# Attention steps with exponentials biased by the negated maximum, staging without a copy, and another TensorE order

### What is the reference?

```python
qkv = x @ Wqkv.T + bqkv
scores = jnp.einsum('bhqd,bhkd->bhqk', q, k) * (1.0 / np.sqrt(hd))
att = jax.nn.softmax(scores, axis=-1)
o = jnp.einsum('bhqk,bhkd->bhqd', att, v)
y = _layer_norm(x + (o @ Wo.T + bo), g1, be1)
idx = jnp.argmax(y @ Wg.T, axis=-1)          # the expert of each token
# then a mixture of experts on y, and a second layer norm
```

### Which lines change?

VectorE no longer writes shifted scores; it negates the maximum, and ScalarE takes eight exponentials of 128x128 out of PSUM, one per head and tile, with the negated maximum as a bias per partition; the semaphore counts twice per step, after heads 0 and 1 and after heads 2 and 3. The oT copy moves from ScalarE to VectorE. GpSimd writes the layer norm's result directly into the staged scatter row, and ScalarE's copy into it goes. On TensorE the transposes of the probabilities come in two halves around the output projection, then the transposes of y, the values of the next item, the ranks, and the logits. VectorE does the copy of the logits and the ranks after the copy of the values, and the choice of the last item's expert one step earlier.

```diff
@@ GpSimd
-                    wait_if(pool, s_yt, i, 1, -1)
-                    wait_if(pool, s_ys, i, 2, -2)
-                    nc.gpsimd.tensor_tensor(yq[:], ym[:], be1b[:].unsqueeze(1).to_broadcast([P, G, DM]),
-                                            ALU.add).then_inc(s_y, 1)
+                    if i >= 5:
+                        pool.wait_ge(s_sc4[(k + 3) % U], scattered(q - (k < 1)))
+                    nc.gpsimd.tensor_tensor(yst[:, (k + 3) % U, :, 0:DM], ym[:],
+                                            be1b[:].unsqueeze(1).to_broadcast([P, G, DM]), ALU.add).then_inc(s_y, 1)
@@ ScalarE
                 if first:
-                    act.wait_ge(s_sh, i + 1)
+                    act.wait_ge(s_nm, i + 1)
                     wait_if(act, s_pt, i, 1, 0)
-                    nc.scalar.activation(pr[:], sh[:], ACT.Exp).then_inc(s_ex, 1)
-                if second:
-                    act.wait_ge(s_ot, i)
-                    wait_if(act, s_po, i, 1, -1)
-                    nc.scalar.copy(oT[:], pO[:, 0:T]).then_inc(s_otc, 1)
+                    for hd in range(NH):
+                        for g in range(G):
+                            c = slice(g * P, (g + 1) * P)
+                            ex = nc.scalar.activation(pr[:, hd, c], pS[:, hd, 0, c], ACT.Exp, bias=nmx[:, hd, g:g + 1])
+                        if hd % 2:
+                            ex.then_inc(s_ex, 1)
+                if ahead:
+                    qk_copy(i + 1)
                 if third:
                     act.wait_ge(s_yt, i - 1)
                     wait_if(act, s_l, i, 1, -2)
                     nc.scalar.copy(yT[:], pB[:, 0:T]).then_inc(s_ytc, 1)
-                if ahead:
-                    qk_copy(i + 1)
-                if third:
-                    if i >= 6:
-                        act.wait_ge(s_sc4[(k + 2) % U], scattered(q - (k < 2)))
-                    nc.scalar.copy(yst[:, (k + 2) % U, :, 0:DM], yq[:]).then_inc(s_ys, 1)
...
@@ VectorE
-                    wait_if(dve, s_ex, i, 1, 0)
-                    nc.vector.tensor_tensor(sh[:].rearrange("p h (g k) -> p h g k", g=G), view,
-                                            mx[:].unsqueeze(3).to_broadcast([P, NH, G, P]), ALU.subtract).then_inc(s_sh, 1)
+                    wait_if(dve, s_ex, i, 2, 0)
+                    nc.vector.tensor_scalar(nmx[:], mx[:], -1.0, None, ALU.mult).then_inc(s_nm, 1)
...
+                    dve.wait_ge(s_ot, i)
+                    wait_if(dve, s_po, i, 1, -1)
+                    nc.vector.tensor_copy(oT[:], pO[:, 0:T]).then_inc(s_otc, 1)
-                if fourth:
+                if 3 <= i < NQ + 2:
                     expert_of(i - 1, (k + 1) % 2)
...
@@ TensorE
                     for g in range(G):
                         mm = nc.tensor.transpose(pO[:, g * P:(g + 1) * P], on[:, g], ident[:])
                     mm.then_inc(s_ot, 1)
+                if first:
+                    pe.wait_ge(s_ex, 2 * i + 1)
+                    for hd in range(2):
+                        for g in range(G):
+                            nc.tensor.transpose(pS[:, hd, 1, g * P:(g + 1) * P], pr[:, hd, g * P:(g + 1) * P], ident[:])
                 if second:
                     pe.wait_ge(s_otc, i)
                     for g in range(G):
                         c = slice(g * P, (g + 1) * P)
                         mm = nc.tensor.matmul(pO[:, c], oT[:, c], wT[:, 3], start=True, stop=True)
                     mm.then_inc(s_po, 1)
+                if first:
+                    pe.wait_ge(s_ex, 2 * i + 2)
+                    for hd in range(2, NH):
+                        for g in range(G):
+                            mm = nc.tensor.transpose(pS[:, hd, 1, g * P:(g + 1) * P], pr[:, hd, g * P:(g + 1) * P], ident[:])
+                    mm.then_inc(s_pt, 1)
+                if third:
+                    pe.wait_ge(s_y, i - 1)
+                    for g in range(G):
+                        mm = nc.tensor.transpose(pB[:, g * P:(g + 1) * P], yst[:, (k + 2) % U, g, 0:DM], ident[:])
+                    mm.then_inc(s_yt, 1)
+                if ahead:
+                    values(i + 1)
...
                 if third:
                     pe.wait_ge(s_ytc, i - 1)
                     for g in range(G):
                         mm = nc.tensor.matmul(pV[:, T + g * E:T + (g + 1) * E], yT[:, g * P:(g + 1) * P], wgT[:], start=True,
                                               stop=True)
                     mm.then_inc(s_l, 1)
-                if first:
-                    pe.wait_ge(s_ex, i + 1)
-                    for h in range(NH):
-                        for g in range(G):
-                            mm = nc.tensor.transpose(pS[:, h, 1, g * P:(g + 1) * P], pr[:, h, g * P:(g + 1) * P], ident[:])
-                    mm.then_inc(s_pt, 1)
-                if ahead:
-                    values(i + 1)
```

More of the change, by code:

```diff
@@ L900, in build_attention @@
         mx = sb("a_mx", [P, NH, G])
-        sh = sb("a_sh", [P, NH, T])
+        nmx = sb("a_nmx", [P, NH, G])
         pr = sb("a_pr", [P, NH, T])
@@ L913, in build_attention @@
         ym = sb("a_ym", [P, G, DM])
-        yq = sb("a_yq", [P, G, DM])
         yT = sb("a_yT", [P, T])
@@ L962, in build_attention @@
         s_mx = sem("a_max_ready")
-        s_sh = sem("a_shifted")
+        s_nm = sem("a_max_negated")
         s_ex = sem("a_exp_ready")
@@ L1107, in step @@
                 if fourth:
-                    pool.wait_ge(s_ys, 2 * i - 4)
+                    pool.wait_ge(s_ys, i - 2)
+                    pool.wait_ge(s_y, i - 2)
                     pool.wait_ge(s_xr, i - 2)
@@ L1165, in step @@
                     nc.scalar.copy(yT[:], pB[:, 0:T]).then_inc(s_ytc, 1)
-                if ahead:
-                    qk_copy(i + 1)
-                if third:
-                    if i >= 6:
-                        act.wait_ge(s_sc4[(k + 2) % U], scattered(q - (k < 2)))
-                    nc.scalar.copy(yst[:, (k + 2) % U, :, 0:DM], yq[:]).then_inc(s_ys, 1)
-                    nc.scalar.copy(yst[:, (k + 2) % U, :, 2 * DM:2 * DM + 1],
-                                   tok[:, bass.ds((i - 2) * G, G)].unsqueeze(2)).then_inc(s_ys, 1)
                 if first:
@@ L1177, in step @@
                     nc.scalar.copy(prT[:, 0:2], pS[:, 0:2, 1]).then_inc(s_pta, 1)
+                if third:
+                    if i >= 6:
+                        act.wait_ge(s_sc4[(k + 2) % U], scattered(q - (k < 2)))
+                    nc.scalar.copy(yst[:, (k + 2) % U, :, 2 * DM:2 * DM + 1],
+                                   tok[:, bass.ds((i - 2) * G, G)].unsqueeze(2)).then_inc(s_ys, 1)
             steps(act, step)
@@ L1270, in step @@
                                             xb[:, 1 - k % 2].rearrange("p g d -> p (g d)"), ALU.add).then_inc(s_out, 1)
[L1271 to L1276, removed]
                 if first:
@@ L1290, in step @@
                     nc.vector.tensor_scalar(ve[:], mv[:, :, 1], EPS, None, ALU.add).then_inc(s_ve, 1)
+                if third:
+                    dve.wait_ge(s_l, i - 1)
                 if first and not is_last(i):
                     v_copy(i + 1, 1 - k % 2)
+                if third:
+                    nc.vector.tensor_copy(lg[:, k % 2],
+                                          pV[:, T:T + G * E].rearrange("p (g e) -> p g e", g=G)).then_inc(s_lc, 1)
+                if i == NQ + 1:
+                    expert_of(i, k % 2)
                 if fourth:
+                    ranks_of(i)
                     place_of(i, k, q)
@@ L1363, in values @@
             def values(i):
-                wait_if(pe, s_lc, i, 1, -2)
-                wait_if(pe, s_r4, i, 5, -18)
+                wait_if(pe, s_vc, i, 1, 0)
+                wait_if(pe, s_lc, i, 1, -3)
+                wait_if(pe, s_r4, i, 5, -23)
                 for g in range(G):
@@ L1421, in step @@
                     mm.then_inc(s_ot, 1)
-                if third:
-                    pe.wait_ge(s_y, i - 1)
-                    for g in range(G):
-                        mm = nc.tensor.transpose(pB[:, g * P:(g + 1) * P], yq[:, g], ident[:])
-                    mm.then_inc(s_yt, 1)
-                if first:
[L1428 to L1432, removed]
+                if first:
+                    pe.wait_ge(s_ex, 2 * i + 1)
+                    for hd in range(2):
+                        for g in range(G):
+                            nc.tensor.transpose(pS[:, hd, 1, g * P:(g + 1) * P], pr[:, hd, g * P:(g + 1) * P], ident[:])
                 if second:
@@ L1438, in step @@
                     mm.then_inc(s_po, 1)
+                if first:
[4 more added lines that the diff above has]
+                    mm.then_inc(s_pt, 1)
+                if third:
+                    pe.wait_ge(s_y, i - 1)
[4 more added lines that the diff above has]
+                    values(i + 1)
+                if third:
+                    if first:
+                        pe.wait_ge(s_vc, i + 1)
```

(7 more changed lines are left out.)

### Where does the old version spend its time?

How to read it: one execution, slowest core, us unless ns; L and a number is a source line. 1 busy time by engine, 2 the same in 40 slices (tenths; PEclk the granted TensorE clock), 3 DMA queues, 4 the chain that set the end, 5 groups by cost and what they waited for, 6 DMA issues and landing times. The chain is left out here.

```text
span 891.8 us, 12166 instructions
## 1 busy us (share of the span) xinstructions
PE 651.6 (73%) x2817; PEld 393.5 (44%) x2817; DVE 700.3 (79%) x1370; ACT 423.7 (48%) x832; POOL 634.6 (71%) x446
## 2 busy tenths in 40 slices
PE   3577796896986886868958666478888883399860
PEld 1332343333334323325423233267777772398760
DVE  4599999999989999999999993157777766077772
ACT  1757465573583573664655432143343320267751
POOL 3769799798797896996997993414555556047785
PEclk9888798997998999988989988599888865599985
DMA  6424444453343444442443500221112401567620
GB/s 167 167 96 145 141 141 145 125 170 144 108 155 128 153 144 134 129 168 101 153 144 123 170 26 15 54 62 49 60 63 72 130 25 66 195 215 235 202 98 19
DMA packets 60324, 107.90 MB, mean 121 GB/s; under 512 B 12824, under 2 KB 34662, under 8 KB 60274
## 3 DMA queue, kind: packets, MB, share of 16 engines
q1 hardware_dynamic: 56882, 100.43, 34.8%
q0 software_dynamic: 2816, 6.37, 2.0%
q10 hardware_dynamic: 576, 0.53, 0.2%
HBM read 83.00 MB, written 11.63 MB: 106 GB/s over the span
## 5 line engine op out<-in xcount | busy, mean ns | idle before, releaser
L348 POOL TENSOR_TENSOR hc<-hb,cR 128x1024 f32<-128x1024 f32 x128 | 299.9, 2353 | 58.6 <-DVE hb L620 55.7
L735 PE MATMUL pY<-hc,ident 128*128 128x512 f32 x512 | 259.3, 647 | 49.4 <-POOL hc L348 45.4
L456 ACT ACTIVATE pA<-delta,aneg 128x512 f32 (+1 forms) x256 | 173.8, 690 | 166.5 <-DVE hb L620 155.1
L735 PEld LDWEIGHTS pY<-hc,ident 128*128 128x128 f32 x512 | 100.9, 205 | 200.6 <-issue 117.8
L620 DVE TENSOR_TENSOR_SCAN hb<-pA,bt 128x512 f32<-128x512 f32 x144 | 167.2, 1202 | 0.4
L620 DVE TENSOR_TENSOR_SCAN hb<-pA,btp 128x512 f32<-128x512 f32 x112 | 135.5, 1210 | 10.4 <-ACT pA L456 9.0
L341 POOL TENSOR_TENSOR btp<-dtu,bR 128x1024 f32<-128x1024 f32 x56 | 131.9, 2355 | 5.7 <-ACT dtu L422 5.7
L608 DVE TENSOR_TENSOR bt<-pU,bR 128x1024 f32<-128x1024 f32 x72 | 86.2, 1198 | 1.2 <-ACT dtu L422 1.2
L694 PE MATMUL pre<-xnT,wtap 128*128 (+1 forms) x128 | 65.4, 661 | 3.2 <-DVE delta L574 2.1
L1087 POOL TENSOR_TENSOR a_rs<-a_ve,a_mhalf 128x2 f32<-128x2 f32 x16 | 11.5, 720 | 70.4 <-DVE a_ve L1290 70.4
L1689 ACT ACTIVATE m_hT<-m_pH,m_w1s 128x128 f32<-128x128 f32 x160 | 43.6, 382 | 10.6 <-PE m_pH L1728 10.1
(11 more groups left out here) (198 smaller groups left out, 1128.2 us busy)
## 6 DMA issues: line engine op xcount, KB each, us to landing
bR<-bc_rows SPq DMA_DIRECT2D x64, 512.0 KB, 4.7
cR<-bc_rows SPq DMA_DIRECT2D x64, 512.0 KB, 3.9
m_w1s<-w1x SPq DMA_DIRECT2D x40, 322.0 KB, 3.0
m_rows<-ysort SPq DMA_DIRECT2D x40, 130.0 KB, 2.7
x_grouped<-x SPq DMA_DIRECT2D x64, 32.0 KB, 1.9
a_xg<-x_grouped SPq DMA_DIRECT2D x16, 128.0 KB, 2.1
w1x<-in_L_ffn_W SPq DMA_DIRECT2D x8, 256.0 KB, 3.3
w<-in_L_ffn_W SPq DMA_DIRECT2D x8, 256.0 KB, 3.7
```

The source lines that it names most:

```text
L348: nc.gpsimd.tensor_tensor(hc[:, n % HCB], hb[:, n % 4], cR[:, n // 2 % RQ, n % 2].unsqueeze(1).to_broadcast([P, H, L]), ALU.mult).then_inc ...
L456: nc.scalar.activation(pA[:, h], at(delta, i, off=h * L), ACT.Exp, scale=aneg[:, h, n:n + 1]).then_inc(s_a, 1)
L735: mm = nc.tensor.matmul(pY[:, h], ident[:], hc[:, n % HCB, h], start=(n == 0), stop=False)
```

### How fast was the old version?

| | |
|---|---|
| time, median of 3 runs (lowest, highest) | 889.98 us (887.47, 891.51) |
| the profiled execution: its time, its span | 893.57 us, 891.8 us |
| busy over the span: PE, DVE, ACT, POOL | 651.6, 700.3, 423.7, 634.6 us |
| 600 to 640 us (attention): PE, DVE, ACT, POOL busy | 33.58, 29.17, 15.27, 20.54 of 40 us |
| granted TensorE clock in 600 to 640, 640 to 680, 680 to 705, 705 to 720 us | 0.91, 0.84, 0.79, 0.93 |

### What was predicted before the run?

The prediction took the attention step as a ring through the engines, carried mostly by VectorE with waits for TensorE: about 9.9 to 9.2 us, 0.7 us less; 16 steps give 11 us, hence 879 us, range 869 to 888.

### What happened to the run time?

The kernel now needs 2.8% less time.

The changed kernel takes 863.84 us (median of 4 runs, 862.34 to 868.7) against 890.67 us before: a ratio of 0.9715, with a 95% interval of 0.9666 to 0.9763.

What follows compares the result with a forecast made beforehand.

Steps and rivals of the forecast that it cites:

- 1.4 us a step was added back for TensorE's work and its low clock: Attention step: VectorE's 7.8 us not reached, as TensorE's work fills over 8 us, more at low clock; about 9.2 us expected.
- ScalarE's copy of half of the transposed probabilities: Attention step, ScalarE: this copy stands behind eight exponentials and three copies, a reason the 7.8 us will not be reached.
- The forecast gain: Each of the 16 attention steps: from about 9.9 to about 9.2 us, 0.7 us less, 11 us in all.
- VectorE's sum of 7.8 us: Attention step on VectorE: 9.9 - 1.2 - 2.1 + 0.2 + 0.95 = about 7.8 us.
- a negation of 0.47 us, put at 0.2: Attention step, VectorE: the added negation of the maximum, estimated at 0.2 us with its wait.
- eight exponentials took 2.17 us (2.4 forecast): Attention step, ScalarE: eight overlapped exponentials at 0.3 us each, about 2.4 us instead of 1.06.
- the oT copy 0.42 us and its wait 0.53 us (0.45 and 0.5): Attention step, VectorE: the added oT copy costs about 0.45 us, plus 0.5 us waiting for its transposes.
- Only the first half of the exponentials shows: Attention step: half the exponentials suffice for the first transposes; the second half overlaps the output projection, so only part shows.
- all of them had trailed by 1.5 us: Attention step, TensorE: the new order removes most of the 1.5 us by which transposes trail the end of the exponential.
- Nothing changed after the last maximum: Outside the attention steps: nothing changes before and after the attention.
- the removed shift: Attention step, VectorE: removing the shift of 1.23 us counts as 1.2 us less in VectorE's sum.
- off the chain that sets the step: Attention step, ScalarE: the oT copy and the copy of tokens, which ScalarE loses, lay off the ring of dependent work.

### Why was the prediction right in direction and too small?

The main cause of the measured 27 us: the attention step became 1.06 us shorter at full clock (9.38 to 8.32 us), and in doing so stopped losing the clock (0.86 to 1.00), which took away the long steps of 11.08 us as well. Over the 15 steps the first is worth 15.5 us and the second 10.3 us. The kernel before shows the second apart when one wait of TensorE in each step is filled with matmuls whose result nobody reads: 880.86 us against 891.52, every step from the fourth on at 9.36 to 9.40 us, and a clock of 1.00.

**The step that failed: 1.4 us a step was added back for TensorE's work and its low clock, which was taken as given.** The prediction added up VectorE's work and waits in the changed step to 7.8 us and then put the step at 9.2 us, because "TensorE's own work fills over 8 us of a step, more in stretches of low clock", and because ScalarE's copy of half of the transposed probabilities would stand behind eight exponentials and three copies. There were no stretches of low clock left. At full clock TensorE was busy 7.5 us in a step before (7.47 of the 9.39 us from 623.41 us) and 7.6 us in a step after (77.92 of 85 us, so 7.63 of 8.32). ScalarE's copy did come 0.48 us after VectorE's, but TensorE did not wait for it.

In the kernel before, the fall followed the 1.1 us in which TensorE waited for the normalised output of the attention. Two neighbouring steps, the first at full clock, the second one of the long ones:

```profile
646.97 0.44 PE L1420 MATMUL a_pO<-ident,a_on 128*128 128x128 f32 x2 [0.55 <-DVE a_on L1262]
...
649.01 1.07 PE L1449 MATMUL a_pS<-ident,a_pr 128*128 128x128 f32 x8
...
656.35 0.55 PE L1420 MATMUL a_pO<-ident,a_on 128*128 128x128 f32 x2 [1.12 <-DVE a_on L1262]
...
659.20 1.95 PE L1449 MATMUL a_pS<-ident,a_pr 128*128 128x128 f32 x8
```

The transposes right after the long wait took 0.55 us for the usual 0.44, and the transposes of the probabilities 1.95 for 1.07. After the change that wait is at most 0.53 us from the first to the last maximum. Filling it in the old kernel kept the clock at 1.00 without any other change, and filling it in the new kernel with the shift and the single exponential put back took that one from 883.74 to 875.44 us. The Trainium skill says of this ("TensorE: Matmul & The Clock Gate", What's actually happening) that the throttled clock is the default and that activity releases it; these runs agree, with 0.86 against 1.00. What beside that wait decides whether a given step falls stays open: with the shift put back, and no filling, a wait of 1.3 us stands in steps at full clock too.

**A size that was off: the step at full clock.** The forecast gain was 0.7 us a step in all; at full clock alone it was 1.06 us. VectorE's sum of 7.8 us was near the 8.32 us measured: a negation of 0.47 us, put at 0.2, and a wait of 0.16 us for the transposes of the probabilities that was still there make up most of the difference. TensorE's work did not stand in its way; beside it TensorE waits only 0.7 us a step.

**What was right.** The sizes of what was added: eight exponentials took 2.17 us (2.4 forecast), the oT copy 0.42 us and its wait 0.53 us (0.45 and 0.5). Only the first half of the exponentials shows: the first transposes start 1.2 us into them, and the second half of the transposes 0.05 us after their end, where all of them had trailed by 1.5 us. Nothing changed after the last maximum (166.1 and 165.9 us).

**What the prediction did not see: the parts need each other.** It put the removed shift down as a saving of its own. With the negation and the biased exponentials alone the old kernel kept its step at 9.40 us, since the oT copy, the projection and the transposes stood behind eight exponentials. With all of the change but these (the shift and the single exponential put back) the step was 8.90 us, a gain of 0.48 us; both together gain 1.06. The prediction put the oT copy on ScalarE off the chain that sets the step and counted only what it costs on VectorE. Behind eight exponentials it is on that chain: with the copy back on ScalarE the step was 0.76 us longer (9.08 us) and the kernel took 878.25 us. And with TensorE's old order the rest of the change makes the kernel slower than it was, 898.75 us against 891.52: the ranks then wait 1.3 us for VectorE's choice of the expert, which now stands behind the oT copy.

What the direct staging of the tokens is worth by itself was not tried, nor was VectorE's new order of the logits, the ranks and the choice of the expert. ScalarE, which lost that copy, waits 2.2 us for the maximum and 1.7 us for the transposed x in each step after, so it is argued, not shown, that the copy was off the chain that sets the step.

### What carries over to other kernels?

Where a granted clock alternates from step to step, price a change at full clock and the clock apart: look at which wait of TensorE comes before the fall, and ask whether the change shortens that wait. A few matmuls that nobody reads, placed in the wait, tell in one run what the clock is worth (here 10.7 us). And a pass saved on one engine can come back as a wait while what is queued behind the longer work on the other engine stays there: here the exponentials alone left the step at 9.40 us, and with the new orders they took it from 8.90 to 8.32.

### What did the runs show of the hardware that was not expected?

The negation of 128x8 numbers took 0.17 us in the first two steps and 0.46 to 0.48 us in the other fourteen. In these it ends with GpSimd's addition into the scatter row that runs beside it (665.67 + 0.46 = 666.13 us against 665.39 + 0.72 = 666.11); in the first two steps no GpSimd instruction runs beside it. The exponentials start only then. The Trainium skill ("SBUF — State Buffer", Who interferes with whom) says that VectorE's tensor_scalar can need the port pair that it shares with GpSimd, and that whoever issues first holds the pair for its whole instruction while the other is blocked; the rows agree, with GpSimd's addition issued first, but no run took the overlap away.

The eight exponentials with a bias per partition have 0.38 us each in the rows, but 2.17 us together, 0.26 us from one to the next ((2.17 - 0.38) / 7). The Trainium skill ("ScalarE: Activation LUTs", What ACT_TABLE_LOAD costs) gives 280 ns + 0.833 ns per element for such an instruction and an overlap of 93 ns. By that, an estimate from that page, one of 128 elements takes 387 ns, which agrees with the row's 382 ns, and the next follows after 294 ns; here it follows sooner, after 0.26 us. The row of all 128 of them (busy us, mean ns, idle time before):

```profile
L1160 ACT ACTIVATE a_pr<-a_pS,a_nmx 128x128 f32<-128x128 f32 x128 | 34.7, 382 | 33.2 <-DVE a_nmx L1253 33.2
```
